# A gated graph network on one core: the first step's sums start two counting batches sooner, and the last chunk of the adjacency is turned by two DMAs

## The chip, the cores and the metric

One core of one Trainium2 chip. The metric is the device time of one execution in microseconds (us). TensorE is called PE, VectorE DVE, ScalarE ACT, GpSimd POOL and SyncE SP, as in the profile.

## The reference

A graph has N = 3125 nodes with 128 features and E = 103125 directed edges (src, dst), sorted by dst; self loops are among them. The features go through a layer norm and a relu, then through five steps of a gated recurrent unit whose input is a sum over neighbours:

```python
def step(h, _):
    messages = h[col] @ W_msg.T + b_msg
    agg = jax.ops.segment_sum(messages, row, num_segments=num_nodes)
    gi = agg @ W_ih.T + b_ih
    gh = h @ W_hh.T + b_hh
    ...
    r = jax.nn.sigmoid(i_r + h_r)
    z = jax.nn.sigmoid(i_z + h_z)
    n = jnp.tanh(i_n + r * h_n)
    h_new = (1.0 - z) * n + z * h
    return (h_new, None)
h = jnp.maximum(_layernorm(x, axis=-1), 0.0)
x = x + h_after_five_steps
```

Here row is src and col is dst.

## The kernel before

The kernel turns the edge list into a dense matrix of edge counts, `adj`, kept in SBUF in 16 bits, and makes each step's sum over neighbours a matrix product with it.

**Counting.** The dst nodes are cut into 521 blocks of 6, three blocks are a counting batch (`b` = 0 to 173), and seven batches fill a chunk of 126 dst nodes (`k` = 0 to 24; the last chunk has 101 nodes and six batches). DVE writes one-hot tiles (line 653) for a round of batches at a time: rounds of 4 batches up to b = 151, then rounds of 2. It has two slots, so round q waits until PE has counted round q - 2 (`blocks_done`). PE multiplies the one-hots of a batch (`count_blocks`, line 1151: six matmuls of 128x150 and 128x100), ACT copies the counts into a staging buffer (`stage_batch`, line 957), and PE's batch b waits until ACT has staged batch b - 2. When the last batch of a chunk is staged, SP issues a DMA transpose of 128 x 3200 values (line 389, 25 blocks of 128) that brings the chunk into the layout that the sums read. Three semaphores tell of landings in turn (`wait_turned`). From chunk 18 on the chunks alternate between two staging buffers, and ACT waits for the landing of the chunk before last before it writes over its buffer.

**The first step's sums, during counting.** The aggregate of the first step is a sum over the 25 chunks for seven column tiles `j` (six of 504 src nodes, tile 6 of 101), in two 16-bit parts. After the count of batch b, PE issues up to `QUOTA` = 2 of these matmuls (`early_sum`, line 1191, tiles 0 to 5). Those of chunk k are allowed from b = 7(k + 1) + `LEAD` on. The first matmul of a chunk waits for the chunk's landing. The sums start at b = 24 and have a backlog in the middle of the counting, because two of the tiles' PSUM banks come free late: first the sums of chunks 0 to 5 without those two tiles, then the same chunks with them, then the rest.

**After the counting.** PE waits until the last batch is staged, then makes tile 6's narrow sums (line 1228, two matmuls of 101 columns for each of chunks 0 to 23), and between them what is left of line 1191. Chunk 24 comes last, for each tile in the order `FIRST` (`first_step`, line 1295), after the wait for its landing. ACT, which also waits for the landings of the last three chunks, brings each tile's sum out of PSUM (line 1048), in the same order. The gate products of tile 0 (`gru_products`, lines 1239 to 1246) write banks in which the sums of tiles 0, 1 and 6 stood, so PE waits for ACT's copies of those three (`aggT_ready`). From there on, PE makes the gate products of tiles 0 to 5, and then the four later steps.

Of the kernel before, what the change touches and what calls it, by code (L numbers as in the profile page):

```python
# [5 lines left out]
def gnn_gated_recurrent_kernel(nc, x, src, dst, W_msg, b_msg, W_ih, W_hh, b_ih, b_hh, out):  # L6
# [19 lines left out]
    P = 128  # L26
# [54 lines left out]
    RELU_AT = {b: range(6 + 2 * b, min(8 + 2 * b, NX)) for b in range(10)}  # L81
    RELU_FIRST = 6
    XT_AT, MSG_AT, MSG_EVERY, MSG_REST, SIGNS_AT, NVAL_AT = 5, 13, 5, 2, 36, 46
    SUMS_FROM, LEAD, QUOTA, LATE_CHUNKS = 24, 9, 2, 6
    EARLY = 6
    HELD_MSGS = 5
    RING = 3
# [13 lines left out]
    with ExitStack() as ctx:  # L101
# [3 lines left out]
        def sem(name):  # L105
            return ctx.enter_context(nc.semaphore(name))
# [114 lines left out]
        blkps = [ps[:, i, 0:BATCH * SW[0]].rearrange("p (b j) -> p b j", j=SW[0]) for i in CBANK]  # L221


        FIRST = [0, 1, EARLY, 2, 3, 4, 5]
        ACC0_BANK = (2, 3, 6, 7, 0, 1, 4)
        acc0 = {j: ps[:, bank, :] for j, bank in enumerate(ACC0_BANK)}

# [51 lines left out]
        blocks_done = sem("blocks_done")  # L279
        counts_staged = sem("counts_staged")  # L280
        adj_turned = [sem(f"adj_turned{i}") for i in range(3)]
        agg_done = sem("agg_done")
        aggT_ready = sem("aggT_ready")
        r_summed = sem("r_summed")
# [46 lines left out]
        def past(n):  # L331


            return n + 1
# [15 lines left out]
        def _(sp):  # L350
# [20 lines left out]
            for k in range(NCH):  # L371
                for j in H0_BEFORE.get(k, ()):
                    sp.wait_ge(msg_lo, j + 1)
                    turn_messages(j, featT0)
                if k == EARLY_AT:
                    sp.wait_ge(xT_ready, NXT)
                if k == EARLY_AT + 2:
                    sp.wait_ge(keyT_ready, NG)
                if k == EARLY_AT + 3:
                    sp.wait_ge(nval_summed, 1)  # L380
                if k == H0_AT:
                    for j in range(NT):
                        sp.wait_ge(msg_turned[j], 16)
                if k == NCH - HELD:
                    sp.wait_ge(blocks_done, NBAT)
                if k == TURN_AT:
                    wait_turned(sp, TURN_AT - 3)
                sp.wait_ge(counts_staged, LASTBAT[k] + 1)
                sp.dma_start_transpose(adj[:, k * RS:(k + 1) * RS].rearrange("p (h l) -> p h l", l=P),
                                       turn[TURN_OF[k]]).then_inc(adj_turned[k % 3], 16)  # L390
            sp.wait_ge(flag_ready, 1)
            fast = sp.value_load(flag[0:1, 0:1], min_val=0, max_val=1)
            with sp.If(fast):
# [39 lines left out]
            with sp.Else():  # L433
                sp.wait_ge(chunk_summed, NCH - HELD + 1)
                for k in range(NCH - 3, NCH):
                    wait_turned(sp, k)
                sp.dma_start(g_dst[0:125, :], dst.rearrange("(p t) -> p t", t=ET)).then_inc(g_edges, 16)
                sp.dma_start(g_srci[0:125, :], src.rearrange("(p t) -> p t", t=ET)).then_inc(g_edges, 16)
                node = g_node.rearrange("p (k f) -> p k f", f=H)
                with sp.Fori(0, STEPS) as s:  # L440
                    sp.wait_ge(g_node_ready, past(NT * (s + 1)))
                    sp.sem_inc(sp_turn, 1)
                    sp.dma_start(msg_dram[0:FULL * KC, :].rearrange("(k p) f -> p k f", p=KC), node[0:KC, 0:FULL]
                                 ).then_inc(g_node_written, 16)
                    sp.dma_start(msg_dram[FULL * KC:N, :], node[0:ROWS[-1], FULL]).then_inc(g_node_written, 16)
                sp.wait_ge(agg_done, past(STEPS * NT))
                sp.wait_ge(h_ready, past(STEPS * NT))
                sp.dma_start(node[0:KC, 0:FULL], x[0:FULL * KC, :].rearrange("(k p) f -> p k f", p=KC)
                             ).then_inc(x_again, 16)
                sp.dma_start(node[0:ROWS[-1], FULL], x[FULL * KC:N, :]).then_inc(x_again, 16)  # L450
                sp.wait_ge(out_added, NT)
                sp.dma_start(out[0:FULL * KC, :].rearrange("(k p) f -> p k f", p=KC), node[0:KC, 0:FULL]
                             ).then_inc(out_written, 16)
                sp.dma_start(out[FULL * KC:N, :], node[0:ROWS[-1], FULL]).then_inc(out_written, 16)
                sp.wait_ge(out_written, 32)
# [70 lines left out]
        def _(v):  # L526
# [215 lines left out]
            with v.If(fast):  # L742
                for k in range(NCH - 3, NCH):
                    wait_turned(v, k)

                def gates_and_parts(s, j, biased):

# [121 lines left out]
        def _(act):  # L869
# [150 lines left out]
            with act.If(fast):  # L1020
                def evac(g, w, bank):
                    act.wait_ge(agg_done, past(g + 1))
                    act.wait_ge(z_summed, past(g))
                    nc.scalar.activation(aggT[:, 0:w], bank[:, 0:w], ACT.Copy, scale=1.0 / H_SCALE  # L1024
                                         ).then_inc(aggT_ready, 1)

                def copy_degrees(t):

                    act.wait_ge(deg_summed, t + 1)
                    nc.scalar.activation(deg[t], in_cells(ps[:, 7, :], t), ACT.Copy).then_inc(deg_ready, 1)  # L1030

                def gates_and_parts(s, j, biased):

                    if j == NT - 2:
                        gates(s * NT + j, WIDTH[j], biased, beside=s)
                        hi_part(s, RING + 1)
                    else:
                        gates(s * NT + j, WIDTH[j], biased)
                        if 1 <= j <= RING:
                            hi_part(s, j - 1)  # L1040

                for k in range(NCH - 3, NCH):
                    wait_turned(act, k)

                def first_step():
                    for i, j in enumerate(FIRST):
                        act.wait_ge(agg_done, past(i + 1))
                        nc.scalar.activation(agg0[j], acc0[j][:, 0:WIDTH[j]], ACT.Identity, scale=invs
                                             ).then_inc(aggT_ready, 1)
                    for j in range(NT):  # L1050
                        gates_and_parts(0, j, False)
                        if j == NT - 3:
                            act.wait_ge(wm_turned, 1)
                            nc.scalar.activation(WmN, ps[:, 7, 0:P], ACT.Identity, scale=invs).then_inc(wm_natural, 1)

                def step(s, last, with_degrees=False):
                    g0 = s * NT
                    hi_part(s - 1, NT - 2)
                    hi_part(s - 1, NT - 1)
                    evac(g0, TW, psAgg[0])  # L1060
                    if with_degrees:
                        act.wait_ge(wc_summed, 1)
                        nc.scalar.activation(WihT[:, :, :], ps[:, 6, 0:3 * P].rearrange("p (g f) -> p g f", g=3), ACT.Copy
                                             ).then_inc(wc_copied, 1)
                        nc.scalar.activation(cdeg, ps[:, 7, 0:3], ACT.Copy).then_inc(wc_copied, 1)
                    for j in range(NT):
                        if with_degrees:
                            copy_degrees(j)
                        if j < (NT - 2 if last else NT - 1):
                            evac(g0 + j + 1, WIDTH[j + 1], psAgg[(j + 1) % 2])  # L1070
                        if last and j == NT - 1:
                            gates_of_end(g0 + j, WIDTH[j])
                        elif last:
                            gates(g0 + j, WIDTH[j])
                        else:
                            gates_and_parts(s, j, True)
                        if last and j == NT - 2:
                            evac(g0 + j + 1, WIDTH[j + 1], psAgg[(j + 1) % 2])

                first_step()  # L1080
                step(1, False, True)
                with act.Fori(2, STEPS - 1) as s:
                    step(s, False)
                step(STEPS - 1, True)
# [7 lines left out]
        def _(pe):  # L1092
# [161 lines left out]
            with pe.If(fast):  # L1254
# [33 lines left out]
                def first_step():  # L1288
                    for j in FIRST:
                        w = WIDTH[j]  # L1290
                        for k in range(NCH - HELD, NCH):
                            if j == FIRST[0]:
                                wait_turned(pe, k)
                            for part in range(2):
                                last = nc.tensor.matmul(acc0[j][:, 0:w],
# [2 lines left out]
                                                        stop=(k == NCH - 1 and part == 1), skip_group_check=True)  # L1298
                        last.then_inc(agg_done, 1)
                    for j in range(NT - 1):  # L1300
                        pe.wait_ge(aggT_ready, past(FIRST.index(j) + 1 if j >= 2 else FIRST.index(EARLY) + 1))
                        gru_products(j, j, agg0[j])
                        if j == NT - 4:
                            pe.wait_ge(aggT_ready, past(NT))
                            nc.tensor.transpose(ps[:, 7, 0:P], WmT[:, :], ident[:, :]).then_inc(wm_turned, 1)
# [113 lines left out]
```

## Time and profile before

| | us |
|---|---|
| median of three runs | 652.0 (651.11 to 652.99) |
| the profiled execution | 652.51 |
| its span | 650.2 |

The span holds all but 2.3 us of the profiled execution's time. The sections that the change touches are the counting (up to 187.9 us of the span) and what lies between it and the first gate product (196.3 us). A busy PE is not PE at its peak, since the ends of pipelined matmuls are modelled; the distance from one start to the next is the better measure of what a matmul costs.

### The profile page before, as it was taken

What the parts mean: (1) busy time and instruction counts of PE and PEld (TensorE: products, weight loads), DVE (VectorE), ACT (ScalarE), POOL (GpSimd) and SP (SyncE); (2) the same over time, 40 slices, a digit from 0 to 9 for tenths busy, and PEclk for the clock granted to TensorE, in tenths of its full rate; (3) what the DMA queues carried; (4) which work ended last, traced back from release to release, by engine and by line L of the source; (5) the groups of instructions that cost most, each with busy time, mean ns of one, the idle gap of its engine ahead of it and who ended that gap; (6) DMA issues with size and microseconds to landing.
All of it is one profiled execution on the core that took longest, in us unless ns stands there. A gap on an engine that the chain in (4) does not pass through costs nothing.

```text
span 650.2 us, 8570 instructions
## 1 busy us (share of the span) xinstructions
PE 591.2 (91%) x3359; PEld 308.1 (47%) x3359; DVE 400.9 (62%) x719; ACT 221.5 (34%) x419; POOL 29.2 (4%) x33
## 2 busy tenths in 40 slices
PE   2277999998999999999989999999999999999993
PEld 1154555555554454444534444454444454444442
DVE  5979999999945775777782333353333353333344
ACT  0497966666635421122231111121111122111111
POOL 2482000000000000000000000000000000000000
PEclk9999999999999999999989999999999999999996
DMA  5159787777770230000022000032000024000111
GB/s 134 40 100 192 135 163 134 145 149 135 132 143 0 48 54 1 1 1 0 1 51 51 0 2 0 1 49 52 0 0 0 0 49 105 15 0 17 32 34 53
DMA packets 124232, 36.07 MB, mean 55 GB/s; under 512 B 115778, under 2 KB 122977, under 8 KB 124195
## 3 DMA queue, kind: packets, MB, share of 16 engines
q1 hardware_dynamic: 123474, 33.94, 27.6%
q0 software_dynamic: 720, 1.61, 0.9%
q8 instruction: 25, 0.41, 0.3%
q14 instruction: 13, 0.10, 0.0%
HBM read 5.28 MB, written 1.60 MB: 11 GB/s over the span
## 4 chain that ended last, share of the span: by engine, by line
PE 67%; DVE 23%; ACT 4%; issue 3%; DMA 2%; DVEq 0%; ACTq 0%
PE ps L1278 40%; DVE adj L653 16%; PE ps L1239 4%; PE ps L1243 4%; PE ps L1240 4%; PE ps L1242 4%; PE ps L1245 4%; PE ps L1246 4%; DVE msgs L780 1%; ACT adj L938 1%; PE ps L1191 1%; DMA adj<-in_dst_dram,adj 1%; DVE work L653 1%; PE ps L1151 1%; DVE adj L638 1%
## 5 line engine op out<-in xcount | busy, mean ns | idle before, releaser
L1278 PE MATMUL ps<-adj,msgs 126*128 126x504 f16 (+2 forms) x1400 | 270.3, 353 | 0.9 <-ACT work L1024 0.9
L1278 PEld LDWEIGHTS ps<-adj,msgs 126*128 126x128 f16 (+1 forms) x1400 | 127.0, 98 | 144.9 <-issue 12.1
L653 DVE TENSOR_TENSOR adj<-work,adj 128x3072 f16<-128x3072 f16 (+1 forms) x129 | 138.6, 1144 | 5.3 <-PE ps L1151 5.3
L1151 PE MATMUL ps<-adj 128*128 128x150 f16 x972 | 80.9, 222 | 20.6 <-DVE adj L653 15.4
L1151 PEld LDWEIGHTS ps<-adj 128*128 128x128 f16 x972 | 63.7, 99 | 63.3 <-DVE adj L653 26.9
L1024 ACT ACTIVATE work<-ps 128x504 f32<-128x504 f32 (+1 forms) x28 | 15.2, 543 | 226.0 <-PE ps L1246 179.9
L1191 PE MATMUL ps<-adj,msgs 126*128 126x504 f16 x288 | 83.8, 375 | 0.0
L957 ACT ACTIVATE msgs<-ps 128x450 f16<-128x450 f32 x132 | 71.7, 550 | 32.9 <-PE ps L1151 31.1
L693 DVE SCALAR_TENSOR_TENSOR ps<-adj,cols,ps 128x504 f32<-128x504 uint16 x36 | 26.5, 743 | 80.7 <-PE ps L1240 72.2
L708 DVE SCALAR_TENSOR_TENSOR work<-ps,cols,work 128x504 f32<-128x504 f32 (+1 forms) x35 | 23.9, 682 | 49.1 <-ACT work L1008 47.7
L693 DVE SCALAR_TENSOR_TENSOR ps<-msgs,cols,ps 128x504 f32<-128x504 uint16 (+1 forms) x48 | 29.7, 637 | 35.9 <-PE ps L1240 29.8
L1014 ACT ACTIVATE work<-ps,cols 128x504 f32<-128x504 f32 (+1 forms) x34 | 21.8, 642 | 71.7 <-DVE ps L693 56.2
L721 DVE TENSOR_TENSOR work<-hT,work 128x504 f32<-128x504 f32 (+1 forms) x35 | 21.8, 624 | 35.8 <-ACT work L1018 35.7
L780 DVE TENSOR_TENSOR msgs<-msgs,adj 126x504 f16<-126x504 f16 (+1 forms) x126 | 38.5, 383 | 0.0
L1239 PE MATMUL ps<-hT,WhhT 128*128 128x504 f32 (+1 forms) x70 | 32.6, 547 | 3.4 <-ACT work L1024 3.1
L1245 PE MATMUL ps<-hT,WhhT 128*128 128x504 f32 (+1 forms) x70 | 32.6, 548 | 0.0
L1242 PE MATMUL ps<-hT,WhhT 128*128 128x504 f32 (+1 forms) x70 | 32.4, 546 | 0.0
L1008 ACT ACTIVATE work<-ps,cols 128x504 f32<-128x504 f32 (+1 forms) x34 | 21.7, 639 | 26.5 <-DVE ps L693 24.0
L1243 PE MATMUL ps<-work,WihT 128*128 128x504 f32 (+1 forms) x58 | 26.4, 537 | 0.0
L1246 PE MATMUL ps<-work,WihT 128*128 128x504 f32 (+1 forms) x58 | 26.4, 537 | 0.0
L1240 PE MATMUL ps<-work,WihT 128*128 128x504 f32 (+1 forms) x58 | 26.3, 536 | 0.0
L957 ACT ACTIVATE adj<-ps 128x450 f16<-128x450 f32 x42 | 22.8, 552 | 8.6 <-PE ps L1151 8.6
(145 smaller groups left out, 439.2 us busy)
## 6 DMA issues: line engine op xcount, KB each, us to landing
msgs<-in_x_dram SPq DMA_DIRECT2D x6, 252.0 KB
out_dram<-msgs SPq DMA_DIRECT2D x6, 252.0 KB
msgs<-msgs SPq DMA_TRANSPOSE x28, 3.1
adj<-msgs SPq DMA_TRANSPOSE x19, 5.7
adj<-in_L_gnn_W_ih_dram SPq DMA_DIRECT2D x1, 192.0 KB, 3.1
adj<-in_L_gnn_W_hh_dram SPq DMA_DIRECT2D x1, 192.0 KB, 3.3
adj<-in_dst_dram,adj POOLq DMA_INDIRECT x10, 2.7
msgs<-adj SPq DMA_TRANSPOSE x7, 3.9
```

The source lines that it names most:

```text
L653: ins = nc.vector.tensor_tensor(slot[q][:, at:at + rows * width].rearrange("p (t j d) -> p t j d", t=rows, d=2), key.broadcast_to(shape), ...
L693: nc.vector.scalar_tensor_tensor(out=to, in0=deg[j], scalar=cdeg[:, gate:gate + 1], in1=to, op0=ALU.mult, op1=ALU.add).then_inc(done, 1)
L957: nc.scalar.activation(to.rearrange("p h (b c) -> p h b c", c=BLK), blkps[b % 2][:, 0:n, :].rearrange("p b (c h) -> p h b c", h=HB), ACT.C ...
L1151: last = nc.tensor.matmul(blkps[b % 2][:, i, low:SW[0]], slot[q][:, (r * NS + t) * P:(r * NS + t + 1) * P], slot[q][:, at:at + SW[0] - low ...
L1191: last = nc.tensor.matmul(acc0[j][:, 0:TW], msgs[0:ROWS[k], mpart(0, k, part):mpart(0, k, part) + H], adj[0:ROWS[k], k * RS + TW * j:k * R ...
L1239: nc.tensor.matmul(psR[:, 0:w], WhhT[:, 0, :], h, start=True, stop=False)
L1240: nc.tensor.matmul(psR[:, 0:w], WihT[:, 0, :], src_agg, start=False, stop=True).then_inc(r_summed, 1)
L1242: nc.tensor.matmul(psH[:, 0:w], WhhT[:, 2, :], h, start=True, stop=True)
L1243: nc.tensor.matmul(psI[:, 0:w], WihT[:, 2, :], src_agg, start=True, stop=True).then_inc(n_summed, 1)
L1245: nc.tensor.matmul(psZ[:, 0:w], WhhT[:, 1, :], h, start=True, stop=False)
L1246: nc.tensor.matmul(psZ[:, 0:w], WihT[:, 1, :], src_agg, start=False, stop=True).then_inc(z_summed, 1)
L1278: last = nc.tensor.matmul(bank[:, 0:w], msgs[0:ROWS[k], mpart(0, k, part):mpart(0, k, part) + H], adj[0:ROWS[k], k * RS + TW * j:k * RS + ...
```

## The change

`LEAD` goes from 9 to 7. The last chunk is turned by two DMAs: the first 12 blocks of 128 (`FRONT`, 1536 src nodes, which hold tiles 0 to 2), then the other 13. The first has a semaphore of its own, `last_front`. In `FIRST`, tile 2 comes before tile 6. PE waits for `last_front` ahead of chunk 24's sums of tiles 0 to 2, and for the second DMA ahead of tile 6. ACT, DVE and SP (SP in the branch that is not taken here) wait for both. The gate products of tile 0 now wait for the copy of tile 6 as the fourth in the order, where it was the third.

```diff
-    SUMS_FROM, LEAD, QUOTA, LATE_CHUNKS = 24, 9, 2, 6
+    SUMS_FROM, LEAD, QUOTA, LATE_CHUNKS = 24, 7, 2, 6
+    FRONT = 12 * P
...
-        FIRST = [0, 1, EARLY, 2, 3, 4, 5]
+        FIRST = [0, 1, 2, EARLY, 3, 4, 5]
...
                 sp.wait_ge(counts_staged, LASTBAT[k] + 1)
-                sp.dma_start_transpose(adj[:, k * RS:(k + 1) * RS].rearrange("p (h l) -> p h l", l=P),
-                                       turn[TURN_OF[k]]).then_inc(adj_turned[k % 3], 16)
+                front = FRONT if k == NCH - 1 else 0
+                if front:
+                    sp.dma_start_transpose(adj[:, k * RS:k * RS + front].rearrange("p (h l) -> p h l", l=P),
+                                           turn[TURN_OF[k]][:, 0:front]).then_inc(last_front, 16)
+                sp.dma_start_transpose(adj[:, k * RS + front:(k + 1) * RS].rearrange("p (h l) -> p h l", l=P),
+                                       turn[TURN_OF[k]][:, front:RS]).then_inc(adj_turned[k % 3], 16)
...
                 for k in range(NCH - 3, NCH):
                     wait_turned(act, k)
+                act.wait_ge(last_front, 16)
...
                             if j == FIRST[0]:
+                                pe.wait_ge(last_front, 16)
+                            if j == FIRST[3]:
                                 wait_turned(pe, k)
...
-                        pe.wait_ge(aggT_ready, past(FIRST.index(j) + 1 if j >= 2 else FIRST.index(EARLY) + 1))
+                        pe.wait_ge(aggT_ready, past(max(FIRST.index(j), FIRST.index(EARLY)) + 1))
```

The change moves PE's sums at every chunk. On PE around batch 43 (chunk 4's first sum is the matmul that waits for `adj_turned1` and `msg_turned1`), before:

```order
L1151 MATMUL ps<-adj 128x150 [waits counts_staged]
L1151 MATMUL ps<-adj 128x100
...
L1159 MATMUL ps<-hT,WmT 128x101 [waits msg_lo,h0_ready,wT_copied]
L1151 MATMUL ps<-adj 128x150 [waits counts_staged,onehots_ready]
L1151 MATMUL ps<-adj 128x100
...
L1191 MATMUL ps<-adj,msgs 128x504 [waits adj_turned1,msg_turned1]
L1191 MATMUL ps<-adj,msgs 128x504
```

And now, at the same place:

```order
L1160 MATMUL ps<-adj 128x150 [waits counts_staged]
L1160 MATMUL ps<-adj 128x100
...
L1200 MATMUL ps<-adj,msgs 128x504 [waits adj_turned1,msg_turned1]
L1200 MATMUL ps<-adj,msgs 128x504
L1160 MATMUL ps<-adj 128x150 [waits counts_staged]
L1160 MATMUL ps<-adj 128x100
...
L1168 MATMUL ps<-hT,WmT 128x101 [waits msg_lo,h0_ready,wT_copied]
L1200 MATMUL ps<-adj,msgs 128x504 x2
```

The matmul that waits for chunk 4's landing stood behind the counts of batch 44 and now stands behind those of batch 42, ahead of the counts of batch 43. In the same way chunk 15's moves from b = 121 to 119, chunk 20's from 156 to 154, and chunk 22's from 170 to 168.

At the end of the counting PE had this (line 1228 are the narrow sums, line 1295 chunk 24):

```order
L1191 MATMUL ps<-adj,msgs 128x504 x2
L1228 MATMUL ps<-adj,msgs 128x101 [waits counts_staged,flag_ready]
L1228 MATMUL ps<-adj,msgs 128x101 x43
L1191 MATMUL ps<-adj,msgs 128x504 x4
L1228 MATMUL ps<-adj,msgs 128x101 x2
L1191 MATMUL ps<-adj,msgs 128x504 [waits adj_turned2]
L1191 MATMUL ps<-adj,msgs 128x504 x11
L1228 MATMUL ps<-adj,msgs 128x101 x2
...
L1295 MATMUL ps<-adj,msgs 128x504 [waits adj_turned0]
L1295 MATMUL ps<-adj,msgs 128x504 x3
L1295 MATMUL ps<-adj,msgs 128x101 x2
L1295 MATMUL ps<-adj,msgs 128x504 x8
```

And it has this now:

```order
L1200 MATMUL ps<-adj,msgs 128x504 x2
L1237 MATMUL ps<-adj,msgs 128x101 [waits counts_staged,flag_ready]
L1237 MATMUL ps<-adj,msgs 128x101 x45
L1200 MATMUL ps<-adj,msgs 128x504 [waits adj_turned2]
L1200 MATMUL ps<-adj,msgs 128x504 x11
L1237 MATMUL ps<-adj,msgs 128x101 x2
...
L1306 MATMUL ps<-adj,msgs 128x504 [waits last_front]
L1306 MATMUL ps<-adj,msgs 128x504 x5
L1306 MATMUL ps<-adj,msgs 128x101 [waits adj_turned0]
L1306 MATMUL ps<-adj,msgs 128x101
L1306 MATMUL ps<-adj,msgs 128x504 x6
```

Four matmuls of 504 columns have left the stretch between the last count and chunk 24; they are done during the counting. In chunk 24's sums, two of 504 columns now stand ahead of the two of 101.

## Rows read from the trace of the kernel before

**Rows 1.** The page: the chain's engines, and the costliest DVE line.

```profile
PE 67%; DVE 23%; ACT 4%; issue 3%; DMA 2%; DVEq 0%; ACTq 0%
...
L653 DVE TENSOR_TENSOR adj<-work,adj 128x3072 f16<-128x3072 f16 (+1 forms) x129 | 138.6, 1144 | 5.3 <-PE ps L1151 5.3
```

**Rows 2.** Windows: stretch, length; busy PE, PEld, DVE, ACT, POOL; PEclk; DMA share, GB/s.

```profile
90.00:150.00 60.00, 56.52 (x572) 35.74 (x570) 60.00 (x54) 38.99 (x72) 0.00 (x0) 1.00 0.77 141
...
187.80:193.62 5.82, 5.65 (x65) 3.76 (x65) 0.00 (x0) 0.08 (x1) 0.00 (x0) 1.00 0.78 149
```

**Rows 3.** The chain after the last count: start, us, what.

```profile
188.02 2.14 PE ps L1228 x44
190.16 0.85 PE ps L1191 x4
...
191.10 2.55 PE ps L1191 x12
```

**Rows 4.** Timeline of ACT and PE's weight loads, 194 to 197 us.

```profile
194.34 1.25 ACT L1048 ACTIVATE msgs<-ps,cols 128x504 f32<-128x504 f32 x2 [6.46 <-PE ps L1295]
195.48 0.35 ACT L1048 ACTIVATE work<-ps,cols 128x101 f32<-128x101 f32 x1
...
196.06 0.40 PEld L1239 LDWEIGHTS ps<-hT,WhhT 128*128 128x128 f32 x2
```

**Rows 5.** Single transposes by line, of chunks 4, 20 and 24: issue, landing.

```profile
L389 SPq DMA_TRANSPOSE adj<-msgs x1: 3723/3723/3723, 70.1 to 70.1; - x1
...
DMA to landing us min/median/max: 7.4/7.4/7.4
...
L389 SPq DMA_TRANSPOSE adj<-msgs x1: 4444/4444/4444, 165.1 to 165.1; - x1
...
DMA to landing us min/median/max: 6.5/6.5/6.5
...
L389 SPq DMA_TRANSPOSE adj<-msgs x1: 3752/3752/3752, 188.0 to 188.0; - x1
...
DMA to landing us min/median/max: 5.6/5.6/5.6
```

**Rows 6.** DMA view, 135.45 to 139 us: chunk 15's transpose, issued at 135.49.

```profile
adj<-msgs SPq DMA_TRANSPOSE x1, 7.4
```

**Rows 7.** Line 368, three transposes of 8 blocks issued from 325.2 to 327.9 us.

```profile
DMA to landing us min/median/max: 3.2/3.3/3.4
```

**Rows 8.** Timeline around batches 42 and 43.

```profile
76.30 0.50 PE L1151 MATMUL ps<-adj 128*128 128x150 f16 x6 [0.46 <-ACT adj L957]
...
77.31 0.50 PE L1151 MATMUL ps<-adj 128*128 128x150 f16 x6 [0.51 <-ACT adj L957]
...
77.92 3.46 DVE L653 TENSOR_TENSOR adj<-work,adj 128x3072 f16<-128x3072 f16 x3 [0.24 <-PE ps L1151]
```

**Rows 9.** Timeline around batches 119 to 123, and DVE's start of the round that follows them.

```profile
141.13 0.49 PE L1151 MATMUL ps<-adj 128*128 128x150 f16 x6
...
142.22 0.50 PE L1151 MATMUL ps<-adj 128*128 128x150 f16 x6 [0.17 <-DVE adj L653]
...
144.50 0.49 PE L1151 MATMUL ps<-adj 128*128 128x150 f16 x6
...
145.45 5.12 DVE L653 TENSOR_TENSOR adj<-work,adj 128x3072 f16<-128x3072 f16 x4
```

**Rows 10.** Timeline around batches 148 to 155.

```profile
165.80 0.83 PE L1151 MATMUL ps<-adj 128*128 128x150 f16 x12 [0.17 <-DVE adj L653]
...
168.30 1.88 DVE L653 TENSOR_TENSOR adj<-work,adj 128x1536 f16<-128x1536 f16 x3 [0.77 <-PE ps L1151]
...
170.24 0.50 PE L1151 MATMUL ps<-adj 128*128 128x150 f16 x6
...
171.72 0.98 ACT L957 ACTIVATE msgs<-ps 128x450 f16<-128x450 f32 x2 [1.43 <-DMA adj<-msgs]
171.88 1.87 DVE L653 TENSOR_TENSOR adj<-work,adj 128x1536 f16<-128x1536 f16 x3
```

More of the change, by code:

```diff
@@ L281, in gnn_gated_recurrent_kernel @@
         adj_turned = [sem(f"adj_turned{i}") for i in range(3)]
+        last_front = sem("last_front")
         agg_done = sem("agg_done")
@@ L436, in _ @@
                     wait_turned(sp, k)
+                sp.wait_ge(last_front, 16)
                 sp.dma_start(g_dst[0:125, :], dst.rearrange("(p t) -> p t", t=ET)).then_inc(g_edges, 16)
@@ L744, in _ @@
                     wait_turned(v, k)
+                v.wait_ge(last_front, 16)
                 def gates_and_parts(s, j, biased):
```

## The prediction, made before the changed kernel ran

> **What bounds the kernel now.** I read the page first. The chain of work that ended last is PE for 67% and DVE for 23%, and the costliest DVE line is the one-hot compare [rows 1]. The windows place the two: from 90 to 150 us DVE is busy 60.00 of 60.00 us, and PE 56.52 with the granted clock at 1.00 [rows 2], so DVE sets the pace of the counting and PE has little room. From 187.8 to 193.62 us DVE is silent and PE is busy 5.65 of 5.82 us [rows 2]; there PE sets the pace. The chain shows that stretch as a string of PE's own sums from 188.02 us on [rows 3]. So the change has two parts with different prices: matmuls that leave a stretch where PE is the bound, and waits that come earlier in a stretch where DVE is the bound and PE has a small slack.
>
> **Part 1: what leaves the tail.** Four matmuls of line 1191 leave the stretch after the last count. The chain gives them 0.85 us [rows 3] (and 2.55 us for the twelve that stay, the same 0.21 us each). If nothing else held the next stage, chunk 24's sums would start 0.85 us sooner, at 192.8 instead of 193.6 us.
>
> Chunk 24 must have landed by then. It is issued at 187.96 and lands 5.6 us later [rows 5], at 193.57: in the kernel before, PE arrived at the moment of the landing, and with an undivided DMA the 0.85 us would become a wait. The change splits it. Eight blocks land 3.2 to 3.4 us after their issue when several follow each other [rows 7], and 25 blocks take 5.6, so a block costs (5.6 - 3.2)/17 = 0.14 us. The front's 12 blocks land 3.2 + 4 x 0.14 = 3.8 us after 187.96, at 191.8: in time. The issue of 25 blocks takes 3752 ns [rows 5], so 12 take 1.8 us and the second DMA is issued at about 189.8; its 13 blocks take 3.2 to 3.4 plus 5 x 0.14, and land between 193.6 (the same bytes as before, nothing extra) and 193.9. PE's tiles 0 to 2, six matmuls of 0.21 us from 192.8 on, last until 194.05, so PE does not wait for it.
>
> ACT does. It waits for both pieces before its first copy. Before, it started at 194.34, released by the end of tile 0's sums [rows 4]. Now these would let it start at 193.5, but the second piece lands at 193.6 to 193.9, and with the further wait instructions I take 0.15 us from landing to start: 193.75 to 194.05. Then comes the new order. Two copies of 504 and the one of 101 took from 194.34 to 195.83 [rows 4], that is 1.49 us; a third copy of 504 ahead of tile 6's adds (1.49 - 0.35)/2 = 0.57. Tile 6 is therefore copied 2.06 us after ACT's start, at 195.8 to 196.1. The first gate product's weight load started at 196.06 [rows 4]; PE itself would now be ready at 195.2 but must wait until 195.85 to 196.15. The tail's balance is -0.2 to +0.1 us. I take 0: the 0.85 us are eaten by ACT's later start and by the fourth copy.
>
> The Trainium skill (DMA: Bandwidth & Descriptors, section "Anatomy of one DMA — SWDGE (gpsimd) path") gives each DMA a constant cost of about 2.0 us, which speaks against a split. By that page, if the two pieces paid it one behind the other, the second would land about 2 us later. The rows on 8 and 25 blocks leave 3.2 - 8 x 0.14 = 2.1 us that do not grow with the blocks [rows 5, 7], so trace and page agree on the size; but three transposes in a row each landed 3.2 to 3.4 us after their own issue [rows 7], so it overlaps and is not paid twice.
>
> **Part 2: what the earlier sums meet in the counting.** The first sum of chunk k now stands behind the counts of batch 7k + 14, eight batches after the chunk's last; batch 119 is counted from 141.13 and batch 123 from 144.50 [rows 9], 0.84 us a batch, so there are 6.7 us between the last count and the first sum, less about 0.6 for ACT's staging (two in a row take 0.98 [rows 10]): 6.1 for a transpose that normally needs 5.6. Some need more: chunk 4's 7.4 [rows 5], chunk 15's 7.4 [rows 6], chunk 20's 6.5 [rows 5]. With the old order all of these landed before PE asked. Where PE waits, it delays the counts behind it, and DVE's room is small: batch 123's counts end 0.5 behind 144.50, and DVE's round that needs them starts at 145.45 [rows 9], of which 0.1 is the way of a semaphore: 0.35 us.
>
> *Chunk 4* lands at 70.09 + 7.4 = 77.49. PE is done with batch 42 at 76.8 and started batch 43 at 77.31 [rows 8]. Now it waits until 77.5, makes two sums (0.43), and starts batch 43 at 77.95: 0.64 later. DVE's next round was waiting for exactly this batch (0.24 us at 77.92 [rows 8]), so DVE is 0.64 late. *Chunk 15* lands at 142.88. PE has batch 119 counted at 141.6 and started batch 120 at 142.22 [rows 9]. Now: 142.9 + 0.43 = 143.35 for batch 120, 1.13 later; batch 123's counts, which ended 0.5 behind 144.50, end at 146.1, and DVE's round at 145.45 [rows 9] starts at 146.2: 0.76 late. *Batches 148 to 151.* Here batches 148 and 149 were counted in one go (twelve matmuls in 0.83 us), and DVE waited 0.77 us for batch 151 [rows 10], at the step to smaller rounds. With chunk 19 moved, two sums stand between 148 and 149: 0.37 late. *Chunk 20* lands at 171.63. ACT waited 1.43 us for it already [rows 10]. PE started batch 154 at 170.24 and had 155 counted 0.75 us after 154; now batch 155 waits for the landing and two sums, and is counted at 172.6 instead of 171.5. DVE's round at 171.88 [rows 10] starts at 172.7, 0.8 later; I let the next round take back 0.1 of it. Of the 0.7 that stay, 0.37 is that of batches 148 to 151, so chunk 20 alone adds 0.35. Chunk 22 comes close too, but at batch 168 ACT waits for its landing in either order. Everything behind a late DVE round is shifted as it stands, DMAs too.
>
> If every late landing comes again at the same chunk: 0.64 + 0.76 + 0.72 = +2.1 us. If none does, only the +0.37 of batches 148 to 151 stays. The late ones are exceptions (most chunks need 5.6), and the changed order of PE's instructions can shift what delays them. I take half of what depends on them: 0.37 + (0.64 + 0.76 + 0.35)/2 = 1.2, less nothing or 0.1 from the tail: **+1.1 us**. Nothing behind the first gate product is changed. PE has no wait there that this shift could fill.
>
> Against the profiled execution's 652.51 us this is 653.6; its median of three runs is 652.0, 0.5 lower, and I forecast from the median: 652.0 + 1.1 = **653.1 us**. About 0.3%, or 2.0 us, is what a measurement of this kernel can tell from no change.
>
> **The rivals.**
>
> *All late landings repeat.* For it: they are large in the one trace that I have, and the counting is governed by DVE, whose order is the same. Against it: three of the chunks only, and for other reasons each time (issue of 4444 ns at chunk 20, 3723 at chunk 4 [rows 5]). 652.0 + 2.1 = 654.1, slower by 0.3%. It decides from a landing later than 6.1 us after its issue on.
>
> *The tail gives its whole 0.85 us.* That needs the second piece to land before 193.4 and ACT's four copies to be done by 195.2; with 0.57 a copy they are not, even if ACT started at the end of tile 0's sums (193.5 + 2.06 = 195.55, a gain of 0.5). With no late landing this gives 652.0 - 0.5 + 0.37 = 651.9, and 651.2 as the bound where neither the copies nor batches 148 to 151 cost anything.
>
> *The split does not overlap.* The second piece then lands 2.1 us later than 193.8, at about 195.9; ACT ends tile 6's copy at 198.1 and the gate products start 2.0 us later than before: 652.0 + 2.0 + 0.37 = 654.4 without any late landing. The rows on three transposes in a row speak against it. By the Trainium skill's constant taken one behind the other the result would be the same.
>
> **How the numbers follow.** Some of the late landings return, 651.9 to 653.9: 0.50, and the forecast is its middle. None returns and the tail is worth between 0 and 0.85: 0.26, 651.2 to 652.4. All return: 0.19, half of it beyond 653.96. The split does not overlap: 0.05. Cutting off what lies above 654.3 and below 651.2 leaves less than 2 in 10 out. Faster by over 0.3% (below 650.0) needs something I have not seen: 0.03. Slower by over 0.3%: half of 0.19, most of 0.05, and a little of the first case, 0.16. Within 0.3%: 0.81.
>
> **What would show it.** The trace after should show PE's line for chunk 24 starting about 4.9 us behind the start of the narrow sums (before: 5.6); ACT's first copy starting at a landing and not at the end of a matmul; an idle time of PE of 0.6 to 0.9 us ahead of the first gate product, ended by ACT; waits of PE for a DMA in front of line 1200, and DVE idle behind them. The time from the last staging to the first gate product's weight load (188.0 to 196.06 before) should be the same within 0.25 us, and the last count should come 0.4 to 2.1 us later. The prediction fails if the last count is not later, or if that last stretch shortens by 0.5 us or more.

## The result and the profile after

The changed kernel takes 654.37 us (median of 14 runs, 653.4 to 655.82) against 652.11 (14 runs, 651.11 to 652.99). The ratio is 1.0034 with a 95% interval of 1.0027 to 1.0042: 2.3 us slower. Forecast were 653.1 us, a range of 651.2 to 654.3, and 0.16 for slower by over 0.3%. The time lies 0.07 us above the range, and slower by over 0.3%, the case that had 0.16.

The profiled execution of the changed kernel took 653.66 us, 1.15 more than that of before (652.51). Its page, after the lines of [rows 1]:

```profile
span 651.2 us, 8571 instructions
...
PE 66%; DVE 19%; DMA 5%; ACT 5%; issue 3%; SPq 1%; ACTq 0%; DVEq 0%
...
L660 DVE TENSOR_TENSOR adj<-work,adj 128x3072 f16<-128x3072 f16 (+1 forms) x129 | 138.5, 1140 | 7.2 <-PE ps L1160 7.1
...
L1200 PE MATMUL ps<-adj,msgs 126*128 126x504 f16 x288 | 84.1, 376 | 2.6 <-DMA adj<-msgs 2.5
```

The compare work of DVE is the same (138.5 us), its idle time before it went from 5.3 to 7.2 us, and the sums of line 1200 (1191 before) now wait 2.5 us for a DMA; DMA rose from 2% to 5% of the chain. The waits between 60 and 188 us (who waited for whom: us in all, times, the longest) show the two links one behind the other. Before, DVE's line:

```profile
DVE adj L653 <- PE ps L1151: 2.0, 4, 0.8
```

After, PE's line, then DVE's:

```profile
PE ps L1200 <- DMA adj<-msgs: 2.5, 3, 1.3
...
DVE adj L660 <- PE ps L1160: 3.8, 5, 1.1
```

Three waits of PE for landings, and DVE is idle 1.8 us longer. The timeline says where. On PE:

```profile
76.69 0.58 PE L1200 MATMUL ps<-adj,msgs 126*128 126x504 f16 x2 [0.83 <-DMA adj<-msgs]
...
142.57 0.60 PE L1200 MATMUL ps<-adj,msgs 126*128 126x504 f16 x2 [1.28 <-DMA adj<-msgs]
...
171.90 0.58 PE L1200 MATMUL ps<-adj,msgs 126*128 126x504 f16 x2 [0.35 <-DMA adj<-msgs]
```

These are the first sums of chunks 4, 15 and 20. And on DVE:

```profile
77.72 1.76 DVE L660 TENSOR_TENSOR adj<-work,adj 128x3072 f16<-128x3072 f16 x1 [0.75 <-PE ps L1160]
...
145.88 1.76 DVE L660 TENSOR_TENSOR adj<-work,adj 128x3072 f16<-128x3072 f16 x1 [0.68 <-PE ps L1160]
...
169.12 1.88 DVE L660 TENSOR_TENSOR adj<-work,adj 128x1536 f16<-128x1536 f16 x3 [1.15 <-PE ps L1160]
```

The wait at 77.72 answers to 0.24 us in [rows 8], the one at 145.88 to none in [rows 9], the one at 169.12 to 0.77 in [rows 10]. The single transposes of chunks 4 and 15 land as late as they did in [rows 5, 6] (7.4 us), that of chunk 20 after 6.2 us where it was 6.5:

```profile
L395 SPq DMA_TRANSPOSE adj<-msgs x1: 3737/3737/3737, 69.1 to 69.1; - x1
...
DMA to landing us min/median/max: 7.4/7.4/7.4
...
L395 SPq DMA_TRANSPOSE adj<-msgs x1: 3797/3797/3797, 135.2 to 135.2; - x1
...
L395 SPq DMA_TRANSPOSE adj<-msgs x1: 4358/4358/4358, 165.5 to 165.5; - x1
...
DMA to landing us min/median/max: 6.2/6.2/6.2
```

(Chunk 15's landing is 7.4 as well.) The end of the counting and the tail, as pieces of the chain (start, us, what):

```profile
188.91 1.43 SPq L393
...
190.38 4.53 DMA adj<-msgs
...
195.06 1.50 ACT msgs L1057 x3
...
196.77 0.36 ACT work L1057
...
197.18 1.11 PE ps L1248 x2
```

The chain left PE, and runs through the second piece's landing (194.91) and ACT's four copies. PE began the narrow sums at 188.98 and chunk 24 at 193.69, 4.71 us later, 5.60 before; the first gate product's weight load started at 197.18, 8.20 us behind the narrow sums, 8.04 before.

### The profile page after: what moved, and what is told of

It reads as the page before. It is cut to its first block, busy times and chain, and to the rows that moved or that the text cites. A ratio compares the mean times of both kernels' runs of the same rounds, so it can differ in the third digit from the quotient of the medians.

```text
span 651.2 us, 8571 instructions
## 1 busy us (share of the span) xinstructions
PE 592.2 (91%) x3359; PEld 309.4 (48%) x3359; DVE 400.9 (62%) x719; ACT 221.9 (34%) x419; POOL 29.1 (4%) x33
## 4 chain that ended last, share of the span: by engine, by line
PE 66%; DVE 19%; DMA 5%; ACT 5%; issue 3%; SPq 1%; ACTq 0%; DVEq 0%
PE ps L1287 40%; DVE adj L660 13%; DMA adj<-msgs 4%; PE ps L1248 4%; PE ps L1249 4%; PE ps L1252 4%; PE ps L1251 4%; PE ps L1254 4%; PE ps L1255 4%; ACT adj L946 1%; DVE msgs L788 1%; DMA adj<-in_x_dram 1%; PE ps L1160 1%; ACT msgs L965 1%; PE ps L1200 1%
## 5 line engine op out<-in xcount | busy, mean ns | idle before, releaser
L660 DVE TENSOR_TENSOR adj<-work,adj 128x3072 f16<-128x3072 f16 (+1 forms) x129 | 138.5, 1140 | 7.2 <-PE ps L1160 7.1
L700 DVE SCALAR_TENSOR_TENSOR ps<-adj,cols,ps 128x504 f32<-128x504 uint16 x36 | 26.5, 744 | 80.8 <-PE ps L1249 72.3
```

What stands on the lines that cost most here:

```text
L660: ins = nc.vector.tensor_tensor(slot[q][:, at:at + rows * width].rearrange("p (t j d) -> p t j d", t=rows, d=2), key.broadcast_to(shape), ...
L700: nc.vector.scalar_tensor_tensor(out=to, in0=deg[j], scalar=cdeg[:, gate:gate + 1], in1=to, op0=ALU.mult, op1=ALU.add).then_inc(done, 1)
```

## The experiments

The first 48 us of the span vary by up to 1 us between profiles, for reasons ahead of anything changed here. So I compare two stretches of each profile: *counting*, from DVE's one-hots of round 5 (48.72 us before, 47.78 after) to PE's first narrow sum, and *tail*, from there to the first gate product's weight load. (Two of the expectations below count from DVE's first round instead, at 24.12 us before; by that measure the counting before is 163.9 us, and the differences are the same.) Each stretch is read from the one profiled execution, the ratio from all of them.

| kernel | ratio to before (95%) | counting, us | tail, us |
|---|---|---|---|
| before | 1 | 139.31 | 8.04 |
| changed | 1.0034 (1.0027 to 1.0042) | 141.20 | 8.20 |
| e1 split and order alone | 1.0001 (0.9991 to 1.0011) | 139.31 | 8.38 |
| e2 LEAD 7 alone | 1.0032 (1.0021 to 1.0042) | 141.82 | 8.14 |
| e3 chunks 4, 15, 20 as before | 1.0003 (0.9993 to 1.0012) | 139.67 | 8.19 |
| e4 five matmuls more | 1.0064 (1.0044 to 1.0084) | 142.65 | 9.02 |
| e5 LEAD 8 | 1.0013 (1.0003 to 1.0024) | 139.77 | 8.21 |
| e9 LEAD 6 | 1.0113 (1.0098 to 1.0129) | 150.10 | 8.16 |
| e6 LEAD 7 from chunk 21, no split | 0.9999 (0.9988 to 1.0009) | 139.29 | 8.09 |
| e7 the same, with the split | 1.0004 (0.9995 to 1.0014) | 139.23 | 8.24 |
| e8 e7 and ACT's copies reordered | 0.9997 (0.9988 to 1.0005) | 139.29 | 7.18 |
| e10 e8 again | 1.0001 (0.9992 to 1.0011) | 139.88 | 7.18 |

### Which half of the change costs

**e1_split_alone**, the changed kernel with the old LEAD:

```diff
-    SUMS_FROM, LEAD, QUOTA, LATE_CHUNKS = 24, 7, 2, 6
+    SUMS_FROM, LEAD, QUOTA, LATE_CHUNKS = 24, 9, 2, 6
```

> The split DMA and the new order alone, with the sums nine batches behind as before. Theory L (the loss is made in the counting, where PE waits for chunks 4, 15 and 20, and by the denser batches 148 to 151): the counting is that of before, DVE's rounds included. In the tail PE reaches chunk 24 at the same place as before, the second piece lands in time for PE, ACT starts 0.1 to 0.4 us later than before and copies tile 6 as the fourth: 0.4 to 0.9 us slower than before in the trace, ratio 1.0006 to 1.0014. Rival S (the split, its waits and the order cost what the whole change costs): 2 us slower, ratio 1.003.

Measured: 652.3 us, ratio 1.0001. The counting is that of before, the tail 0.34 us longer, a little less than expected. The split is not what costs 2 us.

**e2_lead_alone**, the kernel before with one number changed:

```diff
-    SUMS_FROM, LEAD, QUOTA, LATE_CHUNKS = 24, 9, 2, 6
+    SUMS_FROM, LEAD, QUOTA, LATE_CHUNKS = 24, 7, 2, 6
```

> LEAD 7 alone: one DMA for the last chunk, old order of the tiles. Theory L: DVE's rounds late as in the changed kernel (0.65 at chunk 4, 0.75 at chunk 15, 0.4 at batches 148 to 151, 0.1 to 0.3 at chunk 20, 1.9 to 2.1 us in all); in the tail PE waits for the one landing, 0.8 us after it is ready, and the first gate product starts where it started before, counted from the last staging: 1.9 to 2.1 us slower than before, ratio 1.0029 to 1.0032. Rival S: near 1.000, or faster by the 0.85 us that left the tail (0.9987).

Measured: 654.4 us, ratio 1.0032, and PE's waits for landings are 3.1 us in the profile. The counting grows by 2.5 us: here chunk 4 landed 7.7 us after its issue and chunk 20 6.5. The tail is 0.1 longer. So LEAD alone makes the whole loss.

### Is it the three late landings, or closeness everywhere?

**e3_three_late**, the changed kernel with:

```diff
-                    if summed < len(SUMS) and b >= PER * (SUMS[summed][0] + 1) + LEAD:
+                    if summed < len(SUMS) and b >= PER * (SUMS[summed][0] + 1) + (9 if SUMS[summed][0] in (4, 15, 20) else LEAD):
```

> The changed kernel, but the sums of chunks 4, 15 and 20 are allowed nine batches behind, as before; all others seven. Theory L: PE's waits for these three landings go, DVE's rounds keep only the 0.4 us of batches 148 to 151: 0.4 us in the counting and 0.2 in the tail, 0.6 us slower than before, ratio 1.0009, and 1.5 us faster than the changed kernel. Rival D (the sums lie closer behind the counts everywhere, and the loss is spread over all chunks): three chunks of 23 change little, ratio 1.003.

Measured: 652.28 us, ratio 1.0003; counting +0.36. What is left in DVE's timeline is the place that was named for batches 148 to 151:

```profile
167.86 1.88 DVE L660 TENSOR_TENSOR adj<-work,adj 128x1536 f16<-128x1536 f16 x3 [1.15 <-PE ps L1160]
```

0.77 us before, 1.15 now. With three of the chunks put back the rest of LEAD 7 costs 0.4 us in the counting. Rival D (ratio 1.003) lies outside the interval, which ends at 1.0012.

**e5_lead_8** and **e9_lead_6**, the changed kernel with another dose:

```diff
-    SUMS_FROM, LEAD, QUOTA, LATE_CHUNKS = 24, 7, 2, 6
+    SUMS_FROM, LEAD, QUOTA, LATE_CHUNKS = 24, 8, 2, 6
```

> The changed kernel with LEAD 8 instead of 7. Theory L (what costs is a landing that comes after PE asks): every chunk's sums have 0.84 us more room than with 7. Chunk 4's landing comes before PE asks, chunks 15 and 20 leave a wait of 0.1 to 0.2 us that DVE does not feel, batches 148 to 151 cost 0.4 us as before: 0.3 to 0.6 us in the counting, 0.1 to 0.2 in the tail, 0.6 us slower than the kernel before, ratio 1.0009. Rival D (the cost grows evenly with how close the sums lie behind the counts): half of the changed kernel's loss, 1.1 us, ratio 1.0017.

Measured: 652.73 us, ratio 1.0013; counting +0.46, tail +0.17. The two stretches give 0.6 us, the value of theory L; the ratio's interval holds both theories.

```diff
-    SUMS_FROM, LEAD, QUOTA, LATE_CHUNKS = 24, 7, 2, 6
+    SUMS_FROM, LEAD, QUOTA, LATE_CHUNKS = 24, 6, 2, 6
```

> The changed kernel with LEAD 6. Theory L: PE asks for a chunk 5.3 us after its transpose's issue, when a normal landing takes 5.6. The normal chunks cost PE 0.3 us each, which DVE's room of 0.35 us just takes up; the late ones cost DVE 0.84 us more than with LEAD 7: chunk 4 1.5, chunk 15 1.6, chunk 20 1.0 to 1.2, and chunks 13 and 22, free so far, up to 0.6 each; with batches 148 to 151 the counting is 4.5 to 6 us longer than before, and the tail as with 7: ratio 1.007 to 1.009. Rival D (the cost grows evenly with how close the sums lie): half as much again as with LEAD 7, 3.4 us, ratio 1.005.

Measured: 659.88 us, ratio 1.0113, which is 7.4 us. (The profiled execution was the slowest of the five, 662.91, and its counting is 10.8 us longer than before.) The ratios of LEAD 8, 7 and 6 stand for 0.8, 2.2 and 7.4 us, so the even growth of rival D is gone; but theory L, with at most 5.9 us, was also too low. The profile shows two things that it had left out. One is other landings: PE waited 2.17 us for chunk 5 (landed after 6.8 us), which theory L took for a normal one, and 2.12 and 2.28 us for chunks 20 and 22 (6.9 and 7.3 us); at chunk 4, forecast as late, the landing took 5.8 us. The other is the clock. PE, around its first sum of chunk 5:

```profile
80.88 0.50 PE L1160 MATMUL ps<-adj 128*128 128x150 f16 x6 [0.56 <-DVE adj L660]
83.54 1.02 PE L1200 MATMUL ps<-adj,msgs 126*128 126x504 f16 x2 [2.17 <-DMA adj<-adj]
84.36 0.83 PE L1160 MATMUL ps<-adj 128*128 128x150 f16 x6
```

The same six matmuls take 0.83 us behind the wait where they took 0.50 ahead of it. The windows say why (stretch, length; busy time of PE, PEld, DVE, ACT, POOL; granted clock; DMA share, GB/s):

```profile
78.00:81.40 3.40, 2.81 (x41) 1.96 (x37) 3.40 (x5) 2.90 (x9) 0.00 (x0) 1.00 1.15 217
81.40:83.50 2.10, 0.00 (x0) 0.00 (x0) 2.10 (x3) 0.55 (x1) 0.00 (x0) 0.68 1.10 136
83.50:86.00 2.50, 2.46 (x12) 1.39 (x13) 0.74 (x2) 0.55 (x1) 0.00 (x0) 0.50 1.22 254
86.00:88.00 2.00, 2.00 (x16) 1.46 (x14) 0.00 (x0) 0.55 (x1) 0.00 (x0) 0.50 0.79 153
```

The granted clock fell from 1.00 to 0.50 (2.4 to 1.2 GHz) while PE was idle for 2.17 us, and DVE then waited 4.0 us for counts. Behind a second wait, of 2.11 us, the clock was at 0.50 for 3.4 us from 146.99 on. But the profile has two more waits as long:

```profile
178.96 0.58 PE L1200 MATMUL ps<-adj,msgs 126*128 126x504 f16 x2 [2.12 <-DMA adj<-msgs]
...
192.94 0.60 PE L1200 MATMUL ps<-adj,msgs 126*128 126x504 f16 x2 [2.28 <-DMA adj<-msgs]
```

At both the clock stayed at 1.00, in the wait and in the 4 us behind it. It also stayed there around a wait of 1.75 us in e4, and in the changed kernel, with waits of at most 1.28 us, from 60 to 188 us. So the length of the wait alone does not tell whether the clock falls, and what does is not shown. Nor is the clock the main part of this loss. Three of the five executions had a mean granted clock of 0.987 or 0.988, as the kernel before has (0.986 to 0.991 in its fifteen), and took 658.72 to 659.88 us, 7 to 8 us more than before; the two with 0.984 and 0.981 took 660.68 and 662.91. So waiting for landings cost the first 7 us, and the clock came on top in two executions.

### What makes a landing late

In the records of before and of the changed kernel, the late landings of chunks 4, 13 and 15 each go with a transfer of queue 8 (instruction) that starts 5.2 to 5.4 us after the transpose's issue; at chunks 13 and 15 only one of the landing's sixteen increments is late. Not every such transfer delays one: at chunk 8 one starts 5.0 us after the issue (5.2 in e6, e7, e9 and e10), and the landing comes after 5.7; at chunk 24 of the kernel before one starts 5.2 us after it, and the landing comes after 5.6. So the distance alone does not decide. Chunk 13 lands after 7.3 us in the changed kernel, and cost nothing only because its sum was asked for 0.2 us behind that (landing 130.81, sum 131.03), in a part of the counting with a backlog.

**e4_five_more** shifts PE's instructions against the rest:

```diff
             pe.wait_ge(minus_ready, 1)
+            for _ in range(5):
+                nc.tensor.matmul(ps[:, 5, 0:1], ident[:, :], ident[:, 0:1], start=True, stop=True)
```

> The changed kernel with five more matmuls of one column on PE (20 more instructions of PE in the trace), ahead of the first count, where PE waits for DVE anyway; their result is written over. Theory I (a chunk lands late when a transfer of queue 8, instruction, starts 5.2 to 5.6 us after the transpose's issue, and these transfers follow the number of instructions that PE has gone through): 20 instructions earlier is about 1 us earlier, the transfers start 4.2 to 4.6 us after the issue at chunks 4, 13, 15 and 22, these land after 5.6 to 5.8 us, and PE's waits for chunks 4 and 15 go: 1.4 us faster than the changed kernel, ratio 1.0013 to before. Rival C (chunks 4 and 15 land late for what else is under way at that time): landings of 7.4 us at the same chunks, ratio 1.0034 as the changed kernel, or more.

Measured: 656.3 us, ratio 1.0064, two more us where fewer were expected. The single transposes of chunks 4 and 5:

```profile
L395 SPq DMA_TRANSPOSE adj<-msgs x1: 4401/4401/4401, 69.9 to 69.9; - x1
...
DMA to landing us min/median/max: 6.4/6.4/6.4
...
L395 SPq DMA_TRANSPOSE adj<-adj x1: 3792/3792/3792, 77.1 to 77.1; - x1
...
DMA to landing us min/median/max: 6.7/6.7/6.7
```

The instruction transfer that stood 5.4 us behind chunk 4's issue (74.5 us in the changed kernel) now stands 2.4 us behind it (72.3): the landing went from 7.4 to 6.4 us, the issue from 3737 to 4401 ns, and PE's wait there is gone. So far theory I holds, though the transfer moved by 3 us against the issue, not by the 1 us that 20 instructions were to give. But chunk 5 became late (6.7, 5.8 in the changed kernel) and PE waited 1.8 us for it: a transfer of another instruction queue (14), 6.4 us behind its issue in the changed kernel, stands 5.3 us behind it here. LEAD 6 shows the same pair: chunk 4's transfer comes only after the landing, which takes 5.8 us, and chunk 5's stands 5.4 us behind the issue and the landing takes 6.8. Chunk 15's transfer did not move and its landing stayed at 7.4; chunk 22 landed after 7.3 us instead of 6.5, PE waited 0.78 us for it and DVE 0.58; and in the tail another transfer (194.7 us) fell on the two last pieces, which landed after 5.5 and 5.4 us instead of 3.9 and 4.5. So where an instruction transfer falls is part of the cause. What else decides, and which engine's instructions each one brings, and so where it will fall, I did not settle. Rival C is out for chunk 4 only.

### Where the 0.85 us of the tail went

**e6_late_chunks_alone**, the kernel before with:

```diff
-    SUMS_FROM, LEAD, QUOTA, LATE_CHUNKS = 24, 9, 2, 6
+    SUMS_FROM, LEAD, QUOTA, LATE_CHUNKS = 24, 7, 2, 6
...
-                    if summed < len(SUMS) and b >= PER * (SUMS[summed][0] + 1) + LEAD:
+                    if summed < len(SUMS) and b >= PER * (SUMS[summed][0] + 1) + (LEAD if SUMS[summed][0] >= 21 else 9):
```

> The kernel before, with LEAD 7 for chunks 21 and up alone (9 for the others), one DMA for the last chunk, old order. Four matmuls leave the tail as in the changed kernel and chunks 4 to 20 are as before. Theory L: the counting takes 163.9 us from DVE's first round to PE's narrow sums, as before; PE waits for the last landing instead of working, and the tail (narrow sums to the first gate product) is 8.0 to 8.2 us: ratio 1.000. Rival: the sums that left the tail are worth their 0.85 us by themselves, ratio 0.9987.

Measured: 651.68 us, ratio 0.9999; the counting is that of before, and so is the tail (8.09): PE waits 0.78 us for the undivided landing, at 193.11.

**e7_late_chunks_split**, the changed kernel with the same condition:

> The changed kernel with LEAD 7 for chunks 21 and up alone (9 for the others): the split, its order and its waits are in. Theory L: counting 163.9 us as in the kernel before; in the tail PE starts chunk 24 at 4.7 us behind the narrow sums' start instead of 5.6, but ACT starts at the second landing (6.1) and copies tile 6 as the fourth, so the first gate product comes at 8.2: ratio 1.0002. Rival: the split frees PE, and the 0.85 us are won, ratio 0.9987.

Measured: 652.38 us, ratio 1.0004; counting 139.23, tail 8.24, with PE at chunk 24 4.71 us behind the narrow sums. ACT in its timeline:

```profile
193.57 1.82 ACT L1057 ACTIVATE msgs<-ps,cols 128x504 f32<-128x504 f32 x3 [6.27 <-DMA adj<-msgs]
195.27 0.36 ACT L1057 ACTIVATE work<-ps,cols 128x101 f32<-128x101 f32 x1
```

It starts at the landing, and tile 6's copy is the fourth.

**e8_copies_reordered**, e7 and:

```diff
-        FIRST = [0, 1, 2, EARLY, 3, 4, 5]
+        FIRST, COPIES = [0, 1, 2, EARLY, 3, 4, 5], [0, 1, EARLY, 2, 3, 4, 5]
...
-                for k in range(NCH - 3, NCH):
+                for k in range(NCH - 3, NCH - 1):
                     wait_turned(act, k)
                 act.wait_ge(last_front, 16)
...
-                    for i, j in enumerate(FIRST):
-                        act.wait_ge(agg_done, past(i + 1))
+                    for j in COPIES:
+                        if j == COPIES[1]:
+                            wait_turned(act, NCH - 1)
+                        act.wait_ge(agg_done, past(FIRST.index(j) + 1))
...
-                        pe.wait_ge(aggT_ready, past(max(FIRST.index(j), FIRST.index(EARLY)) + 1))
+                        pe.wait_ge(aggT_ready, past(max(COPIES.index(j), COPIES.index(EARLY)) + 1))
```

> As the one with late chunks and split, and ACT changed: it waits for the front alone before its first copy and for the second piece ahead of the second copy, and copies tile 6 as the third (order 0, 1, 6, 2) while PE keeps its order 0, 1, 2, 6. Theory L (ACT's late start and the fourth copy eat the 0.85 us in the tail): ACT starts 5.4 us behind the narrow sums' start, tile 6 is copied at 7.0, PE is ready at 7.15, which is where the first gate product comes: 0.89 us less than before, ratio 0.9987. Rival: something else holds the first gate product at 8.0 to 8.2, ratio 1.000.

Measured: 651.76 us, ratio 0.9997. In the profile ACT is released by the matmul again, copies tile 6 as the third, and the gate's weight load follows at 195.22:

```profile
193.46 1.25 ACT L1059 ACTIVATE msgs<-ps,cols 128x504 f32<-128x504 f32 x2 [5.56 <-PE ps L1308]
194.61 0.34 ACT L1059 ACTIVATE work<-ps,cols 128x101 f32<-128x101 f32 x1
...
195.22 0.41 PEld L1250 LDWEIGHTS ps<-hT,WhhT 128*128 128x128 f32 x2
```

The tail is 7.18 us where 7.15 were expected. So ACT's wait for the second piece and the fourth copy, here changed together, had held the 0.85 us. The ratio forecast for the whole kernel, 0.9987, is not reached: it lies just outside the interval (0.9988 to 1.0005). Whether the kernel is faster at all the comparison cannot tell.

**e10_copies_again** is the same kernel:

> The kernel with LEAD 7 for the chunks from 21 on alone, the split and ACT's copies in the order 0, 1, 6, 2, timed once more, since its gain of 0.87 us in the tail is as large as the uncertainty of one comparison. Theory L: tail 7.2 us again, ratio 0.9987. Rival: what the tail gains is given back later, ratio 1.000.

Measured: 652.05 against 651.86, ratio 1.0001; 0.9987 lies outside the interval again (0.9992 to 1.0011). The tail is 7.18 again. Its profile shows one thing that gives it back: chunk 22, whose sums this kernel also asks for earlier, landed after 7.3 us (6.5 in e8), and DVE lost 0.60 for it.

```profile
184.86 0.83 DVE L660 TENSOR_TENSOR work<-work,adj 128x1280 f16<-128x1280 f16 x1 [0.60 <-PE ps L1162]
```

Behind the first gate product e8 and e10 took 454.4 and 454.8 us, the kernel before 454.1; why is open. (The same stretch took 453.1 us in e6 and 453.9 to 454.1 in the other nine profiles. In e6 alone the granted clock stays at 1.00 where the eleven others have 3.4 us at 0.50, some 138 to 140 us behind the first gate product's weight load.) No version here is shown to beat the kernel before.

## Why the prediction was wrong

**What bounds the kernel** was right: DVE in the counting, PE behind it.

**Part 1, the tail.** The forecast was -0.2 to +0.1 us and 0 was taken; measured +0.16 (8.20 against 8.04). The steps hold: chunk 24's sums 0.89 us sooner (0.85), ACT 0.15 behind the landing (195.06 against 194.91), tile 6 copied 2.07 behind ACT's start (2.06). The second piece landed 4.53 us after its issue, where 3.9 to 4.1 were taken, but it was issued 1.5 us behind the first, where 1.8 were taken; together it landed 6.0 us behind the first issue, for 5.6 to 5.9. The undivided transpose took 5.6, so the split cost 0.4 us there and no second constant of 2.1 us: that rival is out. The Trainium skill (DMA: Bandwidth & Descriptors, section "Anatomy of one DMA — SWDGE (gpsimd) path") gives a DMA a constant cost of about 2.0 us, and gives it for DMAs that GpSimd issues. These two are issued by SP, and by the times above such a constant is not paid twice when one follows the other. The signs named for the tail came too: ACT's first copy began at a landing, and PE was idle 0.68 us ahead of the first gate product, until ACT's copy.

**Part 2, the counting.** The terms were right one by one, except chunk 20's. DVE's shift against the kernel before, read at the rounds behind each place: chunk 4 0.66 us (forecast 0.64), chunk 15 0.75 (0.76), batches 148 to 151 0.38 (0.37), chunk 20 0.13 (0.35; its landing took 6.2 us this time, and 6.5 before). The sum is 1.9, against 2.1 for "every late landing comes again". With the tail that is 2.1 us; measured were 2.3, and the interval (1.8 to 2.7) holds it.

**The step that failed** is "I take half of what depends on them". The late landings were taken for exceptions that one execution happened to show. They were no exceptions even in that one: 10 of its 25 transposes of this kind landed later than 6.1 us after their issue, and those other than chunks 4, 15 and 20 cost nothing because their sums were asked for late enough. And those that cost are part of the program: in ten of the twelve profiles, all but e4's and e9's, chunk 4 lands after 7.0 to 7.7 us, and chunk 15 after 7.4 in all twelve; chunk 20 takes 6.2 to 6.9. The rows of before held the right answer, 652.0 + 2.1 = 654.1, and it was given 0.19. The measured 654.37 is that rival, and its mechanism and price were as told. (The forecast was also called the middle of 651.9 to 653.9, which is 652.9 and not 653.1; neither value would have met the result.) The argument that should have decided stood in the rival's own "for": DVE, which sets the pace, works through the same list in every execution. Against it stood only that the late landings were few, and that the moved matmuls could shift them; in the changed kernel they shifted the instruction transfers by less than 0.2 us against the issues of chunks 4 and 15 (in e2 by 0.4 at chunk 4), and the landings stayed late.

## What to carry to other kernels

Where work is moved ahead of a transfer, compare the new time of asking with the latest landing that the trace shows, transfer by transfer, not with the median: the landings that cost here, of chunks 4 and 15, were late in one profile of this kernel and late in the next one, although others moved (chunk 22's took 6.5 and 7.3 us in two profiles of one kernel). The cost is a cliff: here 0.8, 2.2 and 7.4 us for three equal steps. And when work leaves a stretch, look who else waits for the same event there: PE was freed by the split DMA and ACT was not, and of the 0.85 us 0.68 became an idle PE.

## What was not expected of the hardware

- In the profile with LEAD 6 TensorE had four idle times of 2.11 to 2.28 us in dense work. The granted clock fell to 0.50 (1.2 GHz) in one of them, for 6.8 us, and 0.2 us behind another, for 3.4 us; at the other two it stayed at 1.00, as it did at idle times of 1.75 us (e4) and 1.28 us (the changed kernel).
- A transpose of 25 blocks lands after 5.6 us in most places, and after 7.0 to 7.7 at chunk 4, where an instruction transfer starts 5.1 to 5.8 us behind its issue; where e4 moved that transfer to 2.4 us behind it, the issue itself took 4401 ns instead of 3737, and the landing 6.4 us. Others with a transfer 5.0 to 5.2 us behind the issue (chunk 24 before, chunk 8) landed after 5.6 to 5.7.
- Five matmuls of one column, put where PE is idle, made the kernel 2 us slower than the changed one, through transfers more than 30 us behind them.
